# A two-layer graph network over 32 graphs: row means through two DMAs, a reordered round on TensorE and a reordered fill

**Profile.** The page is one execution under the profiler, slowest core; times in us unless marked ns, Lnnn a source line. Parts: engine busy times, 40 slices in busy tenths (PEclk is TensorE's granted clock), DMA queues, the critical chain, the costliest instruction groups (busy, mean ns, idle before and its releaser), DMA issues.

```text
span 509.2 us, 11261 instructions
## 1 busy us (share of the span) xinstructions
PE 487.3 (96%) x3304; PEld 447.1 (88%) x3304; DVE 414.4 (81%) x1350; ACT 388.0 (76%) x972; POOL 274.3 (54%) x464
## 2 busy tenths in 40 slices
PE   3799999999999999999999999999999999999975
PEld 3578999999999999999999999999999999999974
DVE  3677899888889988888998888899888889988753
ACT  2578887777888777788877778887777888777753
POOL 2176545656655565665556566555656655565541
PEclk9999999999999999999999999999999999999999
DMA  8012222211222212122221112222211222210001
GB/s 271 28 53 64 83 84 82 62 63 40 82 82 82 82 62 60 43 82 82 82 82 62 62 41 82 82 82 82 62 60 43 82 82 82 82 62 21 23 22 42
DMA packets 36619, 35.80 MB, mean 70 GB/s; under 512 B 2432, under 2 KB 35968, under 8 KB 36608
## 3 DMA queue, kind: packets, MB, share of 16 engines
q1 hardware_dynamic: 36608, 35.66, 22.1%
HBM read 27.27 MB, written 8.39 MB: 70 GB/s over the span
## 4 chain that ended last, share of the span: by engine, by line
PE 92%; ACT 3%; DVE 2%; issue 1%; DMA 1%; POOL 0%; SPq 0%; POOLq 0%; DVEq 0%; ACTq 0%
PE bank L613 85%; PE bank L704 5%; PE bank L667 1%; DMA WabT_raw<-WabT 1%; ACT gT_hi L347 0%; ACT W2g L319 0%; ACT squares L412 0%; DVE zT L485 0%; ACT uT_hi L351 0%; ACT beta_bc L320 0%; ACT h L398 0%; ACT Wab_hi L311 0%; DVE x L525 0%; DVE h_lo L446 0%; ACT Q L338 0%
## 5 line engine op out<-in xcount | busy, mean ns | idle before, releaser
L613 PE MATMUL bank<-W_hi,gT_hi 128*128 128x256 f32 x256 | 72.4, 283 | 2.3 <-DVE A_lo L471 1.4
L446 DVE TENSOR_TENSOR uT_lo<-bank,uT_hi 128x512 fp32r<-128x512 f32 x32 | 22.1, 691 | 62.3 <-ACT uT_hi L351 62.3
L613 PE MATMUL bank<-W_hi,gT_lo 128*128 128x256 f32 x256 | 72.3, 282 | 0.0
L613 PE MATMUL bank<-W_lo,gT_hi 128*128 128x256 f32 x256 | 72.1, 282 | 0.0
L260 POOL TENSOR_TENSOR ve<-mv,eps_ln 128x2 f32<-128x2 f32 x32 | 6.2, 195 | 111.4 <-DVE mv L541 111.4
L613 PE MATMUL bank<-Wab_hi,hT_hi 128*128 128x512 f32 x128 | 53.8, 420 | 7.9 <-DVE hT_lo L477 7.9
L372 ACT ACTIVATE g<-g 128x512 f32<-128x512 f32 x64 | 40.5, 633 | 22.4 <-DVE g L464 21.6
L613 PE MATMUL bank<-W_hi,uT_hi 128*128 128x512 f32 x128 | 50.9, 398 | 1.4 <-DVE uT_lo L446 1.4
L613 PEld LDWEIGHTS bank<-W_hi,gT_hi 128*128 128x128 f32 x256 | 48.7, 190 | 3.9 <-DVE A_lo L471 1.6
L613 PE MATMUL bank<-Wab_hi,hT_lo 128*128 128x512 f32 x128 | 50.9, 398 | 0.0
L613 PE MATMUL bank<-W_hi,uT_lo 128*128 128x512 f32 x128 | 50.7, 396 | 0.0
(11 more groups left out here) (111 smaller groups left out, 1823.6 us busy)
## 6 DMA issues: line engine op xcount, KB each, us to landing
x_s<-x SPq DMA_DIRECT2D x32, 256.0 KB, 2.8
xT_s<-xT SPq DMA_DIRECT2D x32, 256.0 KB, 3.0
adjT_s<-adjT SPq DMA_DIRECT2D x32, 256.0 KB, 3.7
out<-y SPq DMA_DIRECT2D x32, 256.0 KB, 2.1
WabT_raw<-WabT SPq DMA_DIRECT2D x1, 512.0 KB, 5.5
W1T_raw<-W1T SPq DMA_DIRECT2D x1, 512.0 KB, 7.2
W2T_raw<-W2T SPq DMA_DIRECT2D x1, 512.0 KB, 8.2
b_bc<-b SPq DMA_DIRECT2D x1, 256.0 KB, 6.2
```

What stands on the lines that cost most here:

```text
L446: dve.tensor_tensor(out_, whole, hi.bitcast(F32), ALU.subtract).then_inc(lo_ready, 1)
L613: i = pe.matmul(out_[:, 0:rhs.shape[-1]], lhsT, rhs, start=n == 0, stop=n == len(pairs) - 1)
```

**Old kernel.**

| | before |
|---|---|
| time, median of 3 runs | 511.96 us (511.34 to 512.03) |
| the profiled execution's own time | 510.99 us |
| its span in the profile | 509.2 us |
| PE busy | 487.3 us (96%) |
| DVE busy | 414.4 us (81%) |
| ACT busy | 388.0 us (76%) |
| POOL busy | 274.3 us (54%) |
| PE's share of the chain that ended last | 92% |

**Reference program.**

```python
h = jnp.maximum(_layernorm(x), 0.0)
deg = jnp.sum(adj, axis=-1, keepdims=True)
agg = jnp.einsum('bij,bjf->bif', adj, h) / jnp.maximum(deg, 1e-6)
x = x + relu(jnp.einsum('bnf,of->bno', jnp.concatenate([h, agg], axis=2), W))
h = jnp.maximum(_layernorm(x), 0.0)
# hypergraph_conv(h, adj, W, b), applied twice:
H = (adj != 0);  w = adj's first row
Dn = 1 / (H @ w);  Be = 1 / H.sum(axis=1)
out = Dn * (H @ (Be * (H^T @ (h @ W^T)))) + b
# second layer:
t = relu(hypergraph_conv(h, adj, W1, b1))
y = hypergraph_conv(layer_norm(t, gamma, beta), adj, W2, b2)
x = x + y + h
```

**Change tried.**

- The means of x's rows, which before were brought along a row of every partition by two transposes on TensorE each round, are now stored to DRAM by one DMA and read back to all partitions by another; VectorE takes the statistics one round earlier for this.
- The subtraction of these means (zT) goes from VectorE to GpSimd; B's low half goes from ScalarE to VectorE.
- TensorE's order is now QV(ahead), g's transposes, y(done), q(b); before it was y, transposes, QV, q.
- x, A and Dn have four buffers, hT two; the loop has four rounds per turn.
- The three starting rounds are replaced by a hand-written fill: loads in another order (the first weight in two pieces), 28 and 14 warm-up transposes for 24, the products that fold gamma and beta into W2 done with broadcast columns, and the work of W2 moved to GpSimd.
- VectorE's and ScalarE's lists are reordered within the round, as shown.

```diff
             def step(b):            # TensorE
...
-                    pe.wait_ge(mv1_ready, ahead.count(1))
-                    for c in range(NC):
-                        i = pe.transpose(ps_mean1[:, part(c)], mv1[:, c, 0:1].to_broadcast([P, P]), ident[:, :])
-                    i.then_inc(mean1_ready, 1)
...
+                if b.exists:
+                    uT(b)
+                if first.exists:
+                    R(first)
+                    A(first, 0)
+                if b.exists:
+                    hidden(b)
+                if first.exists:
+                    A(first, 1)
                 if ahead.exists:
+                    QV(ahead)
+                if b.exists:
+                    g_transposed(b)
                 if done.exists:
+                    y_out(done)
+                if b.exists:
+                    q_raw(b)
+
+            def fill():
+                pe.wait_ge(const_ready, 1)
+                warm_up(28)
+                mean_row(g0)
+                warm_up(14)
+                pe.wait_ge(wab_ready, 2)
+                QV(g0)
+                mean_row(g1)
+                w2_sums()
+                R(g0)
+                A(g0, 0)
+                A(g0, 1)
+                QV(g1)
+                mean_row(g2)
+                cb_sum()
```

```diff
             # SyncE
+            def store_means(g):
+                sp.wait_ge(mv1_ready, g.count(1))
+                sp.dma_start(mean_rows[g.slot].rearrange("(c p) -> p c", p=P), mv1[g.slot][:, :, 0],
+                             allow_slow_non_contiguous=True).then_inc(mean_stored[g.slot], 16)
+
+            def spread_means(g):
+                sp.wait_ge(mean_stored[g.slot], g.spread_count())
+                sp.dma_start(mean_bc[g.slot][:, :],
+                             mean_rows[g.slot].partition_broadcast(P)).then_inc(mean_spread[g.slot], 16)
...
+            def step(b):
+                done, far, next_ = b.plus(-1), b.plus(3), b.plus(4)
+                if next_.exists:
+                    load_x(next_)
+                if far.exists:
+                    load_xT(far)
+                    load_adj(far)
+                    spread_means(far)
+                if done.exists:
+                    store_y(done)
+                if next_.exists:
+                    store_means(next_)
+
+            def fill():
+                load_x(g0)
+                load_xT(g0)
+                for k in range(NC):
+                    sp.dma_start(WabT_raw[:, k, :], WabT[k * P:(k + 1) * P, :]).then_inc(wab_loaded[k], 16)
+                load_adj(g0)
...
```

VectorE's list in the second half of a round, from the second half of conv1 on (shortened to the calls):

```diff
             # VectorE, second half of a round
+                    conv1(b, 1)
+                    stats_2(first)
+                    H_T(ahead)
+                    aggr_2(first)
+                    A_low(first, 0)
+                    A_low(first, 1)
+                    count_1(ahead)
+                    B_e(ahead)
+                    V_low(ahead, 0)
+                    gT_low(b, 0)
+                    gT_low(b, 1)
+                    stats_1(next_)
+                    D_rec(first)
+                    aggr_1(next_)
+                    Be_high(ahead)
+                    V_low(ahead, 1)
+                    Be_low(ahead)
+                    final_y(done)
+                    h2_low(first)
+                    D_n(first)
+                    hT_low(far)
```

More of the change, by code:

```diff
@@ L13 @@
 EPS_DEG = 1e-6
-WARM_UP = 24
+SPREAD_FROM = 3
 TINY = 1.1754944e-38
@@ L64, in gnn_two_layers_kernel @@
     out_v = out.rearrange("b (c p) f -> b p c f", p=P)
+    mean_rows = [nc.dram_tensor(f"mean_rows{i}", [N], F32, kind="Internal").ap() for i in range(2)]
     with ExitStack() as ctx:
@@ L101, in gnn_two_layers_kernel @@
         zT = sb("zT", [P, NC, N])
-        hT_hi, hT_lo = sb("hT_hi", [P, NC, N], F32R), sb("hT_lo", [P, NC, N], F32R)
+        hT_hi = [sb(f"hT_hi{i}", [P, NC, N], F32R) for i in range(2)]
+        hT_lo = [sb(f"hT_lo{i}", [P, NC, N], F32R) for i in range(2)]
         V_hi, V_lo = sb("V_hi", [P, NC, F + 2], F32R), sb("V_lo", [P, NC, F], F32R)
@@ L172, in gnn_two_layers_kernel, with run @@
          norm2_ready, x1b_ready, h2_lo_ready, q_lo_ready, ypart_ready) = (s[n] for n in names)
[L174 to L180, removed]
-                step(Graph(0, b, B))
[L182 to L186, removed]
+        LOOP_FROM, LOOP_ROUNDS = 1, (B - 5) // 4
+        def run(eng, step, fill):
+            for part in fill:
+                part()
+            with eng.Fori(0, LOOP_ROUNDS) as r:
+                for j in range(4):
+                    step(Graph(r, LOOP_FROM + j, B))
+            for b in range(LOOP_FROM + 4 * LOOP_ROUNDS, B + 1):
+                step(Graph(0, b, B))
+        g0, g1, g2, g3, g4 = (Graph(0, k, B) for k in range(5))
         block = ctx.enter_context(nc.Block())
@@ L202, in w1_w2 @@
                     sp.dma_start(b2_bc[:, c, :], b2.partition_broadcast(P)).then_inc(rows_loaded, 16)
[L204 to L219, removed]
+                load_xT(g2)
+                load_adj(g2)
+                store_means(g3)
+            run(sp, step, [fill, lambda: step(g0)])
             for k in (B - 2, B - 1):
@@ L270, in step @@
-                if first.exists and not b.exists:
-                    w1_low()
-                if far.exists:
[L274 to L279, removed]
+                    norm2(first)
@@ L305, in _ @@
-            run(pool, step, {-3: constants, 0: w2_low})
+                    y_part(first)
+            def fill():
+                constants()
+                rstd_1(g0)
+                wab_low()
+                adj_low(g0)
+                rstd_1(g1)
+                gamma_mean()
+                B_low_first()
+                w_low(g0)
+                w1_low()
+                rstd_1(g2)
+                norm2(g0)
+                adj_low(g1)
+                pool.wait_ge(w2g_ready, 1)
+                pool.wait_ge(w2_mean_ready, 1)
+                pool.wait_ge(h2_lo_ready, 1)
+                w2_centre(0)
+                w2_centre(1)
+                w_low(g1)
+                w2_centre(2)
+                w2_centre(3)
+                pool.wait_ge(rows_loaded, 16 * (1 + NC))
+                y_part(g0)
+                w2_low()
@@ new lines, in mean_copy, with w2_scale, w2_high @@
+            def mean_copy():
+                act.wait_ge(w2_sums_ready, 1)
+                act.activation(w2_mean[:, :], ps_mean, ACT.Copy).then_inc(w2_mean_ready, 1)
+            def w2_scale():
+                for o in range(HC):
+                    i = act.activation(W2g[:, o, :], W2T_raw[:, o, :], ACT.Copy, scale=gamma_s[:, o:o + 1])
+                i.then_inc(w2g_ready, 1)
+            def w2_high():
+                act.wait_ge(w2_centred, HC)
+                act.activation(W2_hi[:, :, :], W2c[:, :, :], ACT.Copy).then_inc(w2_hi_ready, 1)
@@ new lines, in B_high @@
+            def B_high(g):
+                act.wait_ge(Be_ready, g.count(1))
+                if g.plus(-1).exists:
+                    act.wait_ge(A_ready, g.plus(-1).count(NC))
+                act.activation(B_hi[:, :, N:N + 1], adjT_s[g.slot][:, :, 0:1], ACT.Copy)
+                for c in range(NC):
+                    i = act.activation(B_hi[:, c, 0:N], HT[:, c, :].bitcast(F32), ACT.Copy, scale=Be[:, c:c + 1])
+                i.then_inc(B_hi_ready, 1)
+            def step(b):
+                done, first, ahead, far = b.plus(-1), b.plus(1), b.plus(2), b.plus(3)
+                if b.exists:
+                    uT_high(b)
@@ L425, in _, with fill @@
-            run(act, step, {-2: wab})
+                    h_2(first)
+                if ahead.exists:
+                    V_high(ahead, 1)
+                    Q_copy(ahead, 1)
+                if first.exists:
+                    h2_high(first)
+                if far.exists:
+                    hT_high(far)
+                if b.exists:
+                    squares_3(b)
+                if ahead.exists:
+                    B_high(ahead)
+            def fill():
+                wab_high(0)
+                wab_high(1)
+                hT_high(g0)
+                adj_high(g0)
+                V_high(g0, 0)
+                Q_copy(g0, 0)
+                B_high(g0)
+                V_high(g0, 1)
+                Q_copy(g0, 1)
+                hT_high(g1)
+                w1_high()
+                mean_copy()
+                adj_high(g1)
+                A_high(g0, 0)
+                A_high(g0, 1)
+                V_high(g1, 0)
+                Q_copy(g1, 0)
+                w2_scale()
+                h_2(g0)
+                h2_high(g0)
+                V_high(g1, 1)
+                Q_copy(g1, 1)
+                cb_copy()
+                B_high(g1)
+                hT_high(g2)
@@ new lines, in aggr_1, with degrees, deg_rec @@
+            def aggr_1(g):
+                for c in range(NC):
+                    i = dve.bn_aggr(mv1[g.slot][:, c, :], stats1[:, c, :])
+                i.then_inc(mv1_ready, 1)
+            def degrees(g):
```

(271 more changed lines are left out.)

597 lines of the change are left out of this document (291 added, 306 removed).

**Predicted.** The prediction took TensorE to bound the kernel, with matmuls following without a gap at 14.85 us a round. From 511.96 us it took 1.5 for the rounds and 8 for the fill: 502.5 us, range 494 to 509.

**Effect.** New time over old: 1.122, so slower.

The changed kernel takes 573.94 us (571.73 to 577.67), the kernel before 512.0 us beside it: a ratio of 1.122, 95% interval 1.115 to 1.128. It is 12% slower. The profiled execution took 577.67 us, with a span of 575.9 us. Runs more than 1.5% above the fastest of their kernel are slow runs and stay out of comparisons; here that concerns only three of the four runs with the store on ScalarE's queue.

What follows compares the result with a forecast made beforehand.

Steps and rivals of the forecast that it cites:

- The step that failed: In the loop, the DMAs of the means have a round of slack and should not be waited for.
- The transposes of the means: TensorE's loop: removing two transposes (0.22 us) and the slower matmul behind them could shrink a round by 0.32 us.
- The new order takes it back: VectorE's stretch to h_lo ends at about 8.5 us, TensorE ready at 8.1: 0.3 us wait before uT, round likeliest 14.8.
- The fill: Before the loop: first QV from 9.7 to 12.5 us, first uT at 23 to 25 us, 6 to 7 us gained.
- The sum: Whole kernel: 511.96 us less 1.5 for the rounds and 8 for the fill gives 502.5 us.
- The rival for slower: Wait before uT grows to 1 us a round, VectorE behind ScalarE: some 15.2 us a round, 516 us; slower 0.07.

**Why the prediction was wrong.**

**The main cause: the store of the means in 256 pieces of 4 bytes.** The step that failed said that the DMAs of the means have a round of slack and should not be waited for. It asked only who waits for the new DMAs, and not who shares the DMA engines with them. The kernel with the means' store taken out took 511.64 us, against 573.94 with it and 512.0 before; with the same 1 KB stored in one piece it took 511.9 us, in 128 pieces 523.88 us. The same kind of store added to the unchanged kernel, in front of its load of x, brought it to 765.7 us. In the changed kernel the load of x lands after 11.0 us instead of 2.8, a load of xT on the chain after 11.67 us, and the store of y after up to 10.9 us instead of 2.4 at most with the store taken out; each of them has something waiting for it. Even for the means the slack was not enough: their store took up to some 9 us to land, GpSimd waited 15.6 us in all for the spread behind it, and the chain that ended last goes through the store in four rounds, 6% of the span. The Trainium skill, DMA: Bandwidth & Descriptors, section "Specifications", says that pieces below 512 bytes are done as read-modify-write; no run here shows what the engine does with one piece, only that a store of 256 of them adds 3.3 us of all 16 engines to the records. The page of the kernel before had 22.1% of DMA time in it and looked as if there was room for anything. That share is an average over the span. In the round of the changed kernel looked at, the store of y, the store of the means and the loads of x and xT go out between 263.71 and 265.28 us, and what counts is when each of them lands.

**The transposes of the means: right.** They and the slower matmul behind them were put at 0.32 us a round. With the store taken out, A's first matmul starts 0.12 us behind R's last, in the timeline of TensorE:

```profile
239.76 0.28 PE L893 MATMUL bank<-V_hi,adj_lo 128*128 128x258 f32 x1
239.88 0.28 PE L893 MATMUL bank<-B_hi,HT 128*128 128x258 f32 x1
240.00 0.28 PE L893 MATMUL bank<-B_lo,HT 128*128 128x258 f32 x1
```

**The new order takes it back: the mechanism right, the size too small.** The prediction put the stretch of VectorE from conv1's second half to the end of h_lo, which was 7.23 us, at about 8.5 us, and, with TensorE ready at 8.1 us, a wait of 0.3 us before uT, so a round of 14.8 us where it was 14.85. With the store taken out, the timelines of VectorE and, below, of TensorE show:

```profile
228.33 0.75 DVE L621 SCALAR_TENSOR_TENSOR g<-bank,Dn,b_bc 128x512 f32<-128x512 f32 x1
...
232.67 1.29 DVE L606 TENSOR_TENSOR gT_lo<-bank,gT_hi 128x512 fp32r<-128x512 f32 x2 [0.33 <-ACT gT_hi L473]
...
236.20 0.68 DVE L606 TENSOR_TENSOR h_lo<-h,h_hi 128x512 fp32r<-128x512 f32 x1
```

```profile
236.41 0.28 PE L893 MATMUL bank<-W_hi,gT_lo 128*128 128x256 f32 x1
236.93 0.39 PE L893 MATMUL bank<-A_hi,h_hi 128*128 128x256 f32 x1 [0.24 <-DVE h_lo L606]
...
251.96 0.38 PE L893 MATMUL bank<-A_hi,h_hi 128*128 128x256 f32 x1 [0.24 <-DVE h_lo L606]
```

From 228.33 to 236.88 are 8.55 us; VectorE stands idle before gT_lo for 0.33 us (forecast: about 0.6), held by ScalarE's copy of the transposes, and uT waits for h_lo in each round. Two rounds start 15.03 us apart, against 14.86 before (238.33 and 253.19), and without the wait it would be 14.85 - 0.32 = 14.53. So the wait costs 0.5 us, not 0.3, and a round loses 0.17 us instead of gaining 0.05. The rows show both parts of the 0.5 us: uT starts 0.52 us behind q's last matmul, where matmuls that wait for nothing start 0.12 apart, and the matmul behind the wait takes 0.23 us (to 237.16) instead of 0.12. The first part, 0.40, is what the prediction's own 8.5 and 8.1 us give, not 0.3; the second, 0.11, it had counted behind the transposes but not behind the wait. The chain of waits in this kernel goes from h_lo through TensorE to the transposes, ScalarE's copy, VectorE and h_lo again, as foreseen. That undoing the order alone would bring back the 0.5 us was not tried.

**The fill: its end right, its worth in the sum too large.** The first QV was forecast from 9.7 to 12.5 us and ran from 10.8 to 13.7, at a granted clock of 1.00 where it had been 0.66; the first uT was forecast at 23 to 25 us and came at 24.9 us. The sum took off 8 us for the fill, though 6 to 7 us gained less 1 us more of waiting in the first round are 5 to 6. With the store taken out, the first uT of the first two rounds stands in the timeline of TensorE:

```profile
24.58 0.39 PE L893 MATMUL bank<-A_hi,h_hi 128*128 128x256 f32 x1 [1.03 <-DVE h_lo L606]
...
41.43 0.28 PE L893 MATMUL bank<-A_hi,h_hi 128*128 128x256 f32 x1
```

The first uT comes 5.7 us before the 30.28 of the kernel before, but the first round takes 16.85 us instead of 14.95, so 1.9 us of that are lost at once. The 29 rounds behind it, at 15.03 instead of 14.85 us, lose 5.0 us more, and the end of the kernel gives back 0.5. That leaves the 0.7 us between the two spans, 509.9 and 509.2 us: the change without the store comes out even because the new order costs what the fill gains.

**The rival for slower** was VectorE behind ScalarE with 15.2 us a round, 516 us. Its numbers do not fit the rest: a wait of 1 us instead of 0.3 makes 14.8 us into 15.5, and the sum then gives about 524 us. The wait does exist, but without the store of the means it leaves the kernel at 511.64 us; the loss came from the DMAs.

**What to carry to other kernels.**

Count the pieces of a DMA, not its bytes, and ask which transfers go out next to it: a store of 1 KB in 4-byte pieces made the 256 KB loads around it land after 11 us instead of 3, and moving it to another queue made it worse (670.6 us at the fastest, against 573.94). A vector that lies one value a partition is better made a row before it is stored, though what making it a row costs no run here shows, or left on the engines: the two transposes that were saved cost 0.32 us a round, the store that replaced them about 2 us (62 us over 29 stores). Where two small gains are added, as the shorter fill and the saved transposes here, look for the wait that the new order makes behind them: half a microsecond a round ate both.

**What the runs showed of the hardware.**

- The time of small DMA pieces shows in the records of the transfers beside them. On a queue of their own, 7,888 small packets had 0.6% of the span to their name, while the 40,800 packets of the other queue took 268.7 us of all 16 engines instead of 128.0.
- An operation of VectorE that reads two tensors in SBUF can be held by one of GpSimd that is under way. In the changed kernel x1 took 1.17 us on average, against 0.69 before and 0.72 with the store taken out. In its trace the 23 of 32 that started while a long operation of GpSimd was under way took 1.35 us on average, the other nine 0.68. Timelines of GpSimd and VectorE in the changed kernel:

```profile
269.43 1.29 POOL L384 TENSOR_TENSOR y<-y,h 128x512 f32<-128x512 f32 x1
```

```profile
269.97 1.30 DVE L693 SCALAR_TENSOR_TENSOR x<-agg,x_s 128x512 f32<-128x512 f32 x1
```

GpSimd ends at 270.72, and x1, which takes 0.68 us alone, 0.55 us later, at 271.27. The Trainium skill, SBUF — State Buffer, section "Terms", says that VectorE and GpSimd share a pair of ports that one of them holds for a whole instruction; by that rule, the trace agrees. In this round it is a consequence, not a cause: GpSimd had waited 2.26 us for the store of y before its two additions to y, and so the second came under x1.
